# Edge lists ahead of the long copies, four looked-up source columns, and an earlier lookup table in a two-layer graph kernel

## What was changed

It has five parts. The copy of the edge attributes in DRAM is issued only when the edge lists have landed. All four source tiles are looked up (LS = 4), in units of four tiles over three pairs of half banks of PSUM; the degree table in DRAM and its 98 gathers go. In the sums pass TensorE does the transposes of the sums ahead of its lookups, and VectorE picks the target columns near the start of a chunk and the source columns at its end. The table and the codes of the first two units are made while the last short chunks run, and for that the early dense chunks put their second product into other banks and wait in another order. The reload of the late chunks is issued in the fifth chunk of the sums pass, not before the pass.

```diff
-LS = 2
+LS = 4
-GLEAD = 10
...
-        look_bank = lambda s, t: (5, 6, 4, 7, 2, 1)[3 * s + t // 2]
-        ps_look = [[ps[:, look_bank(s, t), (t % 2) * LC:(t % 2 + 1) * LC] for t in range(TPC + LS)] for s in range(2)]
+        look_banks = ((5, 6), (4, 7), (2, 1))
+        ps_look = [[ps[:, pair[t // 2], (t % 2) * LC:(t % 2 + 1) * LC] for t in range(TPC)] for pair in look_banks]
...
+        def units(c):
+            return max(c.n + 1, 0) + min(c.n + AHEAD + 1, CH)
+        def look_units(c):
+            first = units(c.back(1)) if c.n > -AHEAD else 0
+            targets, sources = (c.n, lcol, range(TPC)), (c.n + AHEAD, scol, range(TPC, TPC + LS))
+            return list(enumerate([unit for unit in (targets, sources) if 0 <= unit[0] < CH], first))
...
# ScalarE
+            act.wait_ge(s_rows, 32)
+            act.wait_ge(s_win, 64)
             act.dma_start(attrs[0:E, :].rearrange("(a b) d -> a (b d)", a=200),
...
-            act.dma_start(deg_t.rearrange("(c p j) a -> p c (j a)", p=P, j=J),
-                          deg[:, :].rearrange("p (c j) -> p c j", j=J)).then_inc(s_dt, 16)
...
-                    act.activation(zT[:, n.two, :], ps_o2.rearrange("p a b -> p (a b)"), ACT.Gelu,
+                    act.activation(zT[:, n.two, :], ps_xT.rearrange("p a b -> p (a b)"), ACT.Gelu,
...
+                if c.n in (NOW + 10, NOW + 11):
+                    codes(Chunk(2, -AHEAD // 2, c.n - NOW - 10))
...
-            each_chunk(sums_pass, 2, 5, -AHEAD)
+                if c.n == 4:
+                    for i in range(4):
+                        act.wait_ge(d_st1[i], 16 * ((CH - 1 - i) // 4 + 1))
+                        act.wait_ge(d_st1m[i], 16 * late_before(i, CH))
+                    for n in range(NOW, NOW + 4):
+                        load_late(n)
+            each_chunk(sums_pass, 2, 5, 2 - AHEAD)
# TensorE
-                if n.n >= 1:
+                if n.late():
                     pe.wait_ge(d_Ts, 2 * n.n)
+                elif n.n >= 1:
+                    pe.wait_ge(d_og, n.n)
...
+                    elif n.late():
+                        pe.wait_ge(d_og, n.n)
                     elif n.n >= 1:
-                        pe.wait_ge(d_og, n.n)
+                        pe.wait_ge(d_cg, 4 * n.n + q - 1)
...
-                    pe.wait_ge(d_cg, 4 * n.n + i + 3)
-                    mm = pe.matmul(ps_o2[half * D:(half + 1) * D, i, :], wc2[0:HC, :],
+                    pe.wait_ge(d_cg, 4 * n.n + (i + 3 if n.late() else q + 1))
+                    mm = pe.matmul((ps_o2 if n.late() else ps_xT)[half * D:(half + 1) * D, i, :], wc2[0:HC, :],
...
-                if -AHEAD <= b.n < CH:
-                    pe.wait_ge(q_hot, b.n + AHEAD + 1)
-                    if b.n + AHEAD >= 2:
-                        pe.wait_ge(q_sel, b.n + AHEAD - 1)
-                    look(b, range(0 if b.real() else TPC, TPC + LS if b.back(-AHEAD).real() else TPC)).then_inc(q_look, 1)
                 if d.real():
...
                     mm.then_inc(q_fT, 1)
+                if -AHEAD <= b.n < CH:
+                    pe.wait_ge(q_hot, b.n + AHEAD + 1)
+                    for unit, (_, _, tiles) in look_units(b):
+                        if unit >= 3:
+                            pe.wait_ge(q_sel, unit - 2)
+                        look(b, unit, tiles).then_inc(q_look, 1)
# VectorE
+                if c.n == NOW + 7:
+                    table_parts()
+                if c.n == NOW + 9:
+                    table_steps()
...
+                def select(unit, n, at_col, tiles):
+                    dve.wait_ge(q_look, unit + 1)
+                    for i, t in enumerate(tiles):
+                        tile = n * TPC + i
+                        ins = dve.scalar_tensor_tensor(l_sel[t], iota_cf[:, 0:LC], at_col[:, tile:tile + 1],
+                                                   ps_look[unit % 3][i], ALU.is_equal, ALU.mult,
+                                                   accum_out=evars[other][:, TPC + t:TPC + t + 1])
+                    ins.then_inc(q_sel, 1)
...
+                if m.real():
+                    if g.real():
+                        dve.wait_ge(q_ed, g.n + 1)
+                    select(*units_m[0])
                 root_step(2)
...
                 root_step(8)
                 if -AHEAD <= m.n < CH:
-                    ahead = m.back(-AHEAD)
-                    if ahead.real():
-                        k = ahead.n
-                        dve.wait_ge(g_d[k % 4], 16 * (TPC - LS) * (k // 4 + 1))
-                        dve.tensor_copy(evars[other][:, 2 * TPC + LS:ew], d_all[:, k * (TPC - LS):(k + 1) * (TPC - LS)])
...
+                    for unit in units_m[1:] if m.real() else units_m:
+                        select(*unit)
# GpSimd
-            for c in range(CH + GLEAD):
-                if c < CH:
-                    rows_gathered(c)
-                if c == GLEAD:
-                    pool.wait_ge(s_dt, 16)
-                    settled(pool)
-                if c >= GLEAD:
-                    degrees_gathered(c - GLEAD)
+            for c in range(CH):
+                rows_gathered(c)
```

More of the change, by code:

```diff
@@ L98, in build @@
         x1m = nc.dram_tensor("x1m", (N, D), F32).ap()
-        deg_t = nc.dram_tensor("deg_t", (CH * NCH, 1), F32).ap()
         srcs = nc.dram_tensor("srcs", (EP, 1), I32).ap()
@@ L114, in build @@
         x_e = x_all[:, :].rearrange("p (k t h f) -> p k t h f", t=TPC, h=2, f=D)
-        d_all = sb("d_all", [P, ECH * (TPC - LS)])
         x_in = sb("x_in", [P, 4, FREE])
@@ L199, in build @@
         sort_e = sq[:, 1, 0:DE]
-        parts = xT[:, 0, :].bitcast(BF16)[:, 0:LQ * 2 * LC].rearrange("p (g a b) -> p g a b", g=LQ, a=2)
-        steps = zT[:, 0, :].bitcast(F16)[:, 0:LQ * 2 * LC].rearrange("p (g a b) -> p g a b", g=LQ, a=2)
+        parts = cT[:, FREE:2 * FREE].bitcast(BF16)[:, 0:LQ * 2 * LC].rearrange("p (g a b) -> p g a b", g=LQ, a=2)
+        steps = xT[:, 0, :].bitcast(F16)[:, 0:LQ * 2 * LC].rearrange("p (g a b) -> p g a b", g=LQ, a=2)
         l_hot = [a[:, :, :].rearrange("p a b -> p (a b)").bitcast(F16)[:, 0:LQ * LW].rearrange("p (g e) -> p g e", g=LQ)
-                 for a in (sq, outb)]
+                 for a in (zT, outb)]
         l_row = cT[:, 0:LW].bitcast(F16).rearrange("p (s e) -> p s e", s=2)
-        l_sel = [a[:, 1, t * LC:(t + 1) * LC] for a, n in ((xT, TPC), (zT, LS)) for t in range(n)]
+        l_sel = [a[:, 1, t * LC:(t + 1) * LC] for a, n in ((xT, TPC), (sq, LS)) for t in range(n)]
         halves = lambda a: [a[:, i * EC:(i + 1) * EC] for i in range(2)]
@@ L271, in build @@
         s_scale = sem("s_scale")
-        s_dt = sem("s_dt")
         s_centre = sem("s_centre")
@@ L276, in build @@
         g_x = [sem(f"g_x{i}") for i in range(4)]
-        g_d = [sem(f"g_d{i}") for i in range(4)]
         d_x = [sem(f"d_load{i}") for i in range(4)]
@@ L426, in _ @@
             sp.wait_ge(s_attr, 32)
-            sp.wait_ge(q_part, 1)
             sp.wait_ge(d_z, NOW)
@@ L507, in _, with codes @@
             act.wait_ge(s_same, 64)
-            act.dma_start(deg_t.rearrange("(c p j) a -> p c (j a)", p=P, j=J),
-                          deg[:, :].rearrange("p (c j) -> p c j", j=J)).then_inc(s_dt, 16)
             act.wait_ge(s_weights, 16 * 16)
+            def codes(c):
+                act.wait_ge(q_row[c.slot], rows_landed(c))
+                if c.n + AHEAD >= 2:
+                    act.wait_ge(q_look, units(c.back(2)))
+                else:
+                    act.wait_ge(q_part, 6)
+                    for i in range(2):
+                        act.wait_ge(d_st[i], 16 * ((NOW - 1 - i) // 2 + 1))
+                for i in range(LQ):
+                    ins = act.activation(l_hot[c.slot][:, i, looked(c)], l_row[:, c.slot, looked(c)], ACT.Sign,
+                                         bias=step_r[:, i:i + 1])
+                ins.then_inc(q_hot, 1)
             def dense(c):
@@ L571, in load_late @@
                 act.dma_start(x_in[0:parts, n % 4, :], src_ap).then_inc(d_xm[n % 4], 16)
[L573 to L577, removed]
             def sums_pass(c):
@@ L582, in sums_pass @@
                 if c.n < CH:
[L583 to L592, removed]
+                    codes(c)
                 if g.real():
@@ L796, in _, with look @@
             pe.wait_ge(q_step, 3)
-            def look(b, tiles):
-                for t in tiles:
+            def look(b, unit, tiles):
+                for i, t in enumerate(tiles):
                     for g in range(LQ):
                         for a in range(2):
-                            mm = pe.matmul(ps_look[b.slot][t], l_hot[b.slot][:, g, t * P:(t + 1) * P], steps[:, g, a, :],
+                            mm = pe.matmul(ps_look[unit % 3][i], l_hot[b.slot][:, g, t * P:(t + 1) * P], steps[:, g, a, :],
                                            start=g == 0 and a == 0, stop=g == LQ - 1 and a == 1)
@@ L1070, in _, with table_parts, table_steps @@
```

(49 more changed lines are left out.)

## The program it belongs to

```python
deg = ones(N).at[src].add(1.0);  dinv = rsqrt(deg)
w = dinv[src] * dinv[dst]
y = segment_sum(w[:, None] * x[src], dst) + (dinv * dinv)[:, None] * x
x1 = layernorm(x + y)
h = gelu(concat([x1[src], x1[dst], edge_attr]) @ W_m1 + b_m1)
boxes = segment_sum(gelu(h @ W_m2 + b_m2), dst)
c = gelu(concat([x1, boxes]) @ W_c1 + b_c1)
out = layernorm(x1 + x1 + gelu(c @ W_c2 + b_c2))
```

## The kernel as it stood

| | us |
|---|---|
| median of three runs | 1483.68 |
| lowest and highest | 1481.17, 1484.49 |
| the profiled execution | 1480.84 |
| its span | 1479.2 |

### Profiler output for the unedited kernel

One profiled execution on the slowest core, in us unless ns is written; L12 is line 12 of the kernel. 1 busy time (PEld: TensorE's weight loads), 2 busy tenths in 40 slices (PEclk: granted clock), 3 DMA queues, 4 the chain that ended last, 5 costly groups with the idle time before them and its releaser, 6 DMA issues. The chain is left out here.

```text
span 1479.2 us, 24273 instructions
## 1 busy us (share of the span) xinstructions
PE 1081.1 (73%) x6555; PEld 647.7 (44%) x6555; DVE 1146.1 (77%) x3799; ACT 858.6 (58%) x1782; POOL 1116.5 (75%) x1097
## 2 busy tenths in 40 slices
PE   2993888888884000588888885788847999999960
PEld 1221443443442000577777774344434555555530
DVE  5998899999998886499999999255644777777750
ACT  1993666666663110478888886566624666666630
POOL 3887777777777777777777777777777777777775
PEclk9996899998986555799999999799968999999985
DMA  7112555555657774432222331245334332223200
GB/s 178 21 20 50 149 163 174 190 157 182 187 153 247 251 255 137 128 78 56 70 75 77 78 77 43 79 137 153 105 102 92 80 79 73 73 74 76 72 19 8
DMA packets 120522, 163.43 MB, mean 110 GB/s; under 512 B 58854, under 2 KB 76171, under 8 KB 120319
## 3 DMA queue, kind: packets, MB, share of 16 engines
q10 hardware_dynamic: 32839, 99.32, 19.8%
q1 hardware_dynamic: 53068, 32.96, 9.5%
q0 software_dynamic: 34496, 29.76, 9.2%
HBM read 90.31 MB, written 77.51 MB: 113 GB/s over the span
## 5 line engine op out<-in xcount | busy, mean ns | idle before, releaser
L1423 POOL DMA_INDIRECT x_all<-in_x_dram,idx x392 | 416.6, 1063 | 141.6 <-issue 119.2
L1462 POOL DMA_INDIRECT x_all<-x1t,idx x196 | 201.8, 1030 | 61.7 <-issue 53.9
L1471 POOL DMA_INDIRECT out_dram<-x_all,idx x196 | 202.6, 1034 | 59.7 <-issue 58.2
L1450 POOL DMA_INDIRECT x1t<-x_all,idx x196 | 195.6, 998 | 59.8 <-issue 57.6
L771 PE MATMUL ps<-xT,wx_d 64*96 64x512 f32 x392 | 137.7, 637 | 42.2 <-ACT cT L547 26.8
L803 PE MATMUL ps<-zT,sq 128*128 128x196 f16 x1200 | 109.4, 250 | 49.6 <-ACT sq L590 24.5
L777 PE MATMUL ps<-cT,wc 96*64 96x512 f32 x392 | 120.7, 747 | 14.8 <-ACT cT L547 11.2
L803 PEld LDWEIGHTS ps<-zT,sq 128*128 128x128 f16 x1200 | 103.3, 98 | 56.6 <-issue 48.5
L803 PE MATMUL ps<-zT,outb 128*128 128x196 f16 x1152 | 103.6, 248 | 22.2 <-DVE zT L1241 20.6
L1431 POOL DMA_INDIRECT d_all<-deg_t,idx x98 | 96.0, 979 | 29.9 <-issue 29.3
L757 PE MATMUL ps<-centre,zT 128*128 128x128 f32 x784 | 108.3, 297 | 13.6 <-DVE outb L1131 7.3
(11 more groups left out here) (184 smaller groups left out, 2627.2 us busy)
## 6 DMA issues: line engine op xcount, KB each, us to landing
x_in<-in_x_dram ACTq DMA_DIRECT2D x48, 512.0 KB, 4.3
x1t<-x_in ACTq DMA_DIRECT2D x48, 512.0 KB, 5.1
out_dram<-outb ACTq DMA_DIRECT2D x48, 512.0 KB
x_in<-next_t SPq DMA_DIRECT2D x49, 256.0 KB, 3.4
x1m<-x_in ACTq DMA_DIRECT2D x17, 512.0 KB, 4.2
x_in<-x1m ACTq DMA_DIRECT2D x17, 512.0 KB, 4.6
x_all<-in_x_dram,idx POOLq DMA_INDIRECT x392
cT<-look_t SPq DMA_DIRECT2D x49, 128.0 KB
```

Of the source, the lines that this page charges most:

```text
L1423: pool.indirect_dma_start(x_e[:, c, t, h, :], None, x, at(c, h * TPC + t)).then_inc(g_x[c % 4], 16)
L1450: pool.indirect_dma_start(x1t, at(c, 2 * TPC + t), x_e[:, c, t, 1, :], None, bounds_check=N - 1, oob_is_err=False).then_inc(q_sc[c % 4], 16)
L1462: pool.indirect_dma_start(x_e[:, k, t, 0, :], None, x1t, at(k, t)).then_inc(r_ga[n % 4], 16)
L1471: pool.indirect_dma_start(out, at(k, 3 * TPC + t), x_e[:, k, t, 0, :], None, bounds_check=N - 1, oob_is_err=False).then_inc(r_sc[n % 4], 16)
```

## Measured

Run time went up by 0.89%.

| | us |
|---|---|
| before, median of four runs beside it | 1482.96 |
| after, median of four runs | 1495.77 (1495.37 to 1497.26) |
| ratio after to before | 1.0089, 95% interval 1.0073 to 1.0105 |
| span of the profiled execution | 1495.3 |

The kernel became slower by 0.9%, about 13 us. First the lines that answer to the earlier trace rows. The degree gathers are gone; the first fence has the groups of GpSimd of the kernel after (count, busy us, mean ns, idle before and what ended it).

The account below looks back on a forecast made before the run. The sums pass was taken to set the start of the closing indirect DMAs: first factor 619 + pass 315 = 934, plus 9 us of stores, 943 against 945.8, 3 us gained; predicted 1480 us, range 1464 to 1495.

Parts of the forecast that it names:

- Which chain matters: GpSimd's stores into x1t: only about 15 of 126 us can be had, since they wait for the sums pass.
- The price of a chunk: Sums pass: two more columns raise the period from 6.16 to about 6.85 us, first to last factor 283.7 to about 315.
- strongest way to slower: Sums pass: three full engines wait for each other, period 7.2 us, time about 1496 us; slower at all had 0.35.
- The start of the pass: First factor of the sums pass comes at about 619 us instead of 644.4.
- The edge lists: VectorE's wait of 5.2 us for the source rows goes.
- The gap: 18.4 us idle before the first lookup closes with earlier table and codes; about 6 us table work moves into short chunks.
- The dense pass: Early dense chunks: the new PSUM layout costs nothing that VectorE, their limit, would see.
- The tail: After the last factor: one chunk's stores and their landing take 9 us.
- The sum: End of the stores: 619 + 315 = 934 for the last factor, plus 9, is 943 against 945.8, 3 us gained.

## Review

### Why the prediction was wrong

The main cause of the loss is the sums pass: the time from its first to its last factor grew from 283.7 to 332.2 us, 48.5 us, more than the 30.1 us by which it starts earlier. What the forecast had left out of these 48.5 us is a ring of waits through TensorE, ScalarE and VectorE, which makes a chunk 7.2 us long where the fullest engine has 6.7 us of work. With ScalarE's squares put ahead of its fourth code instruction and nothing else changed, the pass takes 312.5 us, 19.7 less, and the kernel 1479.1 us (0.9985 of the kernel before on the same chip, where the change as made is 1.0089 of it); with TensorE's transposes put between its two lookup units instead, 314.1 us and 1478.6. The other 28.8 us stay when the ring is cut. They go with VectorE's work, from 6.1 to 6.7 us a chunk, and with the last seven steps between factors (29.6 us before, 33.8 with the ring cut).

- **Which chain matters.** The prediction said that only about 15 of GpSimd's 126 us could be had, since the sums pass ends with it. That held: the kernel before without the 98 gathers, and without anything in their place, took 1475.6 us against 1482.3, 6.6 us less.
- **The price of a chunk, the step that failed.** It said: 6.16 us becomes about 6.85, and 283.7 us become about 315 (the 30 us that it added make 314). Measured were 7.2 and 332.2. The engines' work was counted rightly: VectorE is busy 6.7 us a chunk, and with the ring cut a chunk takes 6.8 us and the pass 312.5 to 314.1. What was missed is the way round: lookups, codes, squares, the head of VectorE's next chunk and the transposes that now stand ahead of the lookups add up to 14.4 us per two chunks, 7.2 each, longer than any engine's own work. The prediction named, as its strongest way to slower, that the three full engines wait for each other, with 7.2 us and 1496 us, and the time came out at 1495.8; but it gave no path that makes the 7.2, and its forecast went by the work. To weigh it rightly one would have had to add up that path over the diff's new order, two chunks round, instead of adding up engines.
- **The start of the pass.** It said: first factor at 619. It came at 614.3, but mostly not for the reasons given, so that the two are near each other is luck. The edge lists were to bring 5.2 us; VectorE's wait for the source rows fell from 5.22 to 1.39 us, but the wait ahead of it, for the sources of the histogram, grew from 4.95 to 7.12, and GpSimd's first gather was released 1.7 us earlier. The gap was put down to table and codes made late; with only the reload of the late chunks put back ahead of the pass the first factor came at 633.1 again, so most of the gap was ScalarE waiting there for stores to land. What the early table brings by itself was not run.
- **The dense pass.** It said that the new layout costs nothing that VectorE would see. It gained: with the old PSUM banks and waits of these chunks put back, the first factor came at 628.9 and the kernel took 1510.4 us, 14.6 more. The gain is TensorE's clock: with the old layout a chunk took 9.63 us where the granted clock was 1.00, but 10.28 to 11.9 where it fell, 10.2 on the mean; with the new one the clock stayed at 1.00 and a chunk took 9.69. VectorE, busy for 39.0 of 40 us with the new layout and 37.1 with the old, was their limit only while the clock held.
- **The tail.** 9 us were allowed from the last factor to the landing of the last store; it took 13.8 (946.5 to 958.2, and 2.1 of landing), as the last chunks, with nothing to look up, come 3.8 us apart and GpSimd needs 5.2 for each.
- **The sum.** 614.3 + 332.2 + 13.8 = 960.3 for the end of the stores, where 619 + 315 + 9 = 943 was forecast. The 17.2 us of the pass are the whole miss; that the early start (4.7 us) and the longer tail (4.8 us) cancel is luck.
- **What two columns cost.** With two columns gathered again and all else kept, the pass took 306.2 us, but GpSimd was the limit, its last store at 960.3, and the kernel took 1492.1 us. So looking up all four columns is no mistake in itself: with the rest of the change and the ring cut, the kernel took 1478.6 to 1479.1 us, 0.2% less than the kernel before on the same chip.

The Trainium skill, page "Perfetto Trace Analysis", section "Optimization Strategy", says to look for the gaps of the engine that matters and find which semaphore ends them. The trace agrees: VectorE was 93% busy from 700 to 800 us and 98% with the ring cut, and its gaps ended by ScalarE's squares, 12 in this stretch with 4.9 us in all and up to 0.8 us each, were the only ones of weight.

### What to carry to other kernels

When three engines are each nearly full, do not forecast the period from the fullest: follow one buffer's way round through the engines in their new order, divide by the number of buffers, and take the larger of the two. Here the ring gave 7.2 us and the work 6.7. A ring can be cut at more than one place: one cut moved ScalarE's squares, for which VectorE waited, ahead of the last of four code instructions, the other moved half of TensorE's lookups ahead of the transposes that waited for VectorE, and each made the pass 18 to 20 us shorter. An idle time marked "issue" ahead of work that needs no DMA may still be a wait for stores, if a reload stands before it in the engine's order.

### What the runs showed of the hardware

The granted clock of TensorE in the early dense chunks depended on the PSUM banks and waits of the same matmuls. In the changed kernel it stayed at 1.00, which is the 2.4 GHz level; with the old banks and waits it was 0.87 to 0.91 on the mean of 40 us stretches, a mix of that level and 1.2 GHz. TensorE was busy for more of the time there (from 260 to 300 us for 34.4 of 40 us against 30.8, with 160 matmuls against 164), in part because matmuls at the lower level take longer. With the old banks and waits and the clock still at 1.00, the engine waits three times a chunk: 0.86 us ahead of the second half of its first product, 0.36 us ahead of its second product and 0.55 us behind it, and the eight matmuls of the second product take 1.94 us. In the next chunk the clock falls within that product, and with the same two waits ahead of it the eight take 3.18:

```profile
263.52 1.94 PE L786 MATMUL ps<-cT,wc 96*64 96x512 f32 x8 [0.36 <-ACT cT L563]
266.01 1.09 PE L755 MATMUL ps<-ident,x_in 128*128 128x128 f32 x8 [0.55 <-DVE x_in L1164]
...
273.15 3.18 PE L786 MATMUL ps<-cT,wc 96*64 96x512 f32 x8 [0.36 <-ACT cT L563]
```

In the changed kernel the engine waits the same 0.86 us, not at all ahead of the second product, and 1.30 us behind it, and the eight take 2.08 in the chunks from 150 to 433 us:

```profile
306.98 2.08 PE L790 MATMUL ps<-cT,wc 96*64 96x512 f32 x8
...
310.35 1.06 PE L757 MATMUL ps<-ident,x_in 128*128 128x128 f32 x8 [1.30 <-ACT zT L574]
```

The Trainium skill, page "TensorE: Matmul & The Clock Gate", section "What's actually happening", says that a gate lets the clock through at one of two rates according to how busy TensorE has lately been. The two levels fit these rows; which of the waits made it fall, no run here shows.

GpSimd's gathers took longer in the kernel with the busier VectorE: from 240 to 360 us the mean was 1086 ns in the changed kernel, with VectorE busy for 117.1 us, and 1030 ns in the same kernel with the old dense layout, with 111.1. VectorE's busy time alone does not set it: in the kernel before, with 111.6 us, the row gathers of that stretch took 1058 ns. The Trainium skill, page "GPSIMD Engine Reference", section "1. Specifications", says that GpSimd shares its interfaces to SBUF with VectorE, and that VectorE instructions in a 2-port mode or with two SBUF inputs contend for them. The trace agrees in direction between the first two kernels; that this is the cause was not tested.
